# Delta rule of a fused eight-layer kernel: blocks of four steps, packed operands, segments of 64 steps, spread over experts and projections

## The diff under test

A block of the rule covers four time steps instead of two. The preparation folds the dependence within a block into its operands, with all pairs of steps in the block (`gram`, `cross` are 4x4 a block). Keys and the two moved operands are copied by ScalarE into tiles where the 8 channels lie side by side. A quarter's 256 steps are loaded in four segments of 64, with two buffers, each prepared on its own, and the output of a segment is stored when it ends. A segment has 12 units: 4 of preparation and 8 of two blocks. Of the 48 units 36 go to the experts and 12 to the projections, which run in two passes of two chunks. In the output stage they go to eight slots a pair.

```diff
-                l1f_experts(nc, k, x, w, w1_high, w1_rest, n_all, gates, scratch, part)
-                l2_project(nc, k, x, cuts, n_all, scratch, H, HD, EPS, part)
+                with Stage(nc, f"l2r{part}") as st:
+                    rule = DeltaRule(nc, st, scratch, part - 1) if part else None
+                    l1f_experts(nc, k, x, w, w1_high, w1_rest, n_all, gates, part, rule)
+                    l2_project(nc, k, x, cuts, n_all, scratch, H, HD, EPS, part, rule)
...
-    BLOCKS = S // 2
-    RING = 8
-    GROUP = 4
+    L = 4
+    SEGMENTS = 4
+    T = S // SEGMENTS
+    BLOCKS = T // L
+    RING = 4
+    GROUP = 2
     PRE = 4
-    SLOTS = PRE + GROUPS
+    UNITS = PRE + BLOCKS // GROUP
...
+        def dots(out, other, gap):
+            w = L - gap
+            diagonal = out[:, :, :, :].rearrange("p b i j -> p b (i j)")[:, :, gap:gap + (w - 1) * (L + 1) + 1:L + 1]
+            then(nc.vector.tensor_tensor(tmp(HD, w), k4[:, :, :, 0:w], other[:, :, :, gap:L], ALU.mult))
+            then(nc.vector.tensor_reduce(diagonal, tmp(HD, w).rearrange("p d b j -> p b j d"), AX.X, ALU.add))
...
+            for gap in range(1, L):
+                dots(self.gram, k4, gap)
...
         elif step == 1:
+            for gap in range(L):
+                dots(self.cross, qr[:, 0:HD, :, :], gap)
         elif step == 2:
+            for i in range(L - 1):
+                w = L - 1 - i
+                then(nc.vector.tensor_tensor(tmp(2 * HD, w), mu[:, :, :, i:i + 1].to_broadcast([P, 2 * HD, B, w]),
+                                             spread(self.gram, i, i + 1, 2 * HD), ALU.mult))
+                op = nc.vector.tensor_tensor(mu[:, :, :, i + 1:L], mu[:, :, :, i + 1:L], tmp(2 * HD, w), ALU.subtract)
...
         else:
+            for i in range(1, L):
+                w = L - i
+                then(nc.vector.tensor_tensor(tmp(2 * HD, w), mu[:, :, :, i:i + 1].to_broadcast([P, 2 * HD, B, w]),
+                                             spread(self.cross, i, i, 2 * HD), ALU.mult))
+                op = nc.vector.tensor_tensor(qr[:, :, :, i:L], qr[:, :, :, i:L], tmp(2 * HD, w), ALU.add)
...
+    def block(self, dve, segment, b):
...
+        nc.vector.tensor_tensor(prod[:, :, :, :, 0:HD].rearrange("p t a v k -> p (t a) v k"), bcast(terms[:, 0, :, :], 1, 2 * L),
+                                bcast(self.moved[:, t, :, :].rearrange("p t a k -> p (t a) k"), 2, HD),
                                 ALU.mult).then_inc(self.products_ready, 1)
...
+        nc.vector.tensor_tensor(terms[:, 1:L + 1, :, :], bcast(rows[:, HD:2 * HD, t].rearrange("p v t -> p t v"), 3, HD),
+                                bcast(self.keys[:, t, :], 2, HD), ALU.mult).then_inc(self.outer_ready, 1)
...
+    def assist(self, act, unit):
+        segment, u = divmod(unit, self.UNITS)
...
+        if u == self.PRE - 2:
+            act.wait_ge(self.own_ready, segment + 1)
+            self.nc.scalar.activation(self.keys[:, :, :], self.kk[segment % 2][:, :, :].rearrange("p d t -> p t d"),
+                                      ACT.Copy).then_inc(self.keys_packed, 1)
...
-    ST = 4
+    ST, PASSES, CH = 2, 2, 4
+    UNITS = 6
...
+                for trip in range(PASSES):
+                    t2 = trip * ST
...
+                    for s in streams:
+                        norm_dve_centre(nc, dve, ns, t2 + s + 1, chunk_at(x, part * CH + trip * ST + s), bank[s][0][:, :], cen[s][:, :])
+                    if rule:
+                        rule.advance(dve, CH * 9 + trip * UNITS + 0)
+                    for s in streams:
+                        norm_dve_vareps(nc, dve, ns, t2 + s + 1, bank[s][1][:, :], vareps[s][:, :], 1e-5)
+                    if rule:
+                        rule.advance(dve, CH * 9 + trip * UNITS + 1)
...
-    SLOTS = 2 + FT
+    SLOTS = 4 + FT
```

More of the change, by code:

```diff
@@ L1481, in store @@
[L1481 to L1500, removed]
+        HD, T, L, B = self.HD, self.T, self.L, self.BLOCKS
@@ new lines, in __init__ @@
+        self.kk = [st.sbuf(f"k{n}", [P, HD, T]) for n in range(2)]
+        self.rows = [st.sbuf(f"rows{n}", [P, 4 * HD, T]) for n in range(2)]
+        self.beta = [st.sbuf(f"beta{n}", [P, T]) for n in range(2)]
+        self.moved = st.sbuf("moved", [P, T, 2, HD])
+        self.keys = st.sbuf("keys", [P, T, HD])
+        self.ring = st.sbuf("ring", [P, self.RING * L, 2, HD, HD + 1])
+        self.terms = st.sbuf("terms", [P, 2, L + 1, HD, HD])
+        self.gram = st.sbuf("gram", [P, B, L, L])
@@ new lines, in __init__ @@
+        self.cross = st.sbuf("cross", [P, B, L, L])
+        self.k_loaded, self.v_loaded, self.q_loaded, self.beta_loaded = (
+            [st.sem(f"{n}_loaded{m}") for m in range(2)] for n in ("k", "v", "q", "beta"))
+        self.stored = st.sem("o_stored")
+        self.pre_step = st.sem("pre_step")
+        self.own_ready = st.sem("own_ready")
+        self.pre_ready = st.sem("pre_ready")
+        self.keys_packed = st.sem("keys_packed")
+        self.moved_packed = st.sem("moved_packed")
@@ new lines, in __init__, with by_dim @@
+        self.placed = st.sem("placed")
+        self.products_ready = st.sem("products_ready")
+        self.errors_ready = st.sem("errors_ready")
+        self.outer_ready = st.sem("outer_ready")
+        self.state_ready = st.sem("state_ready")
+        self.pre_marks = 0
+    def by_dim(self, name, d, segment):
+        rows = self.scratch[name][self.part][d * self.H:(d + 1) * self.H, :].rearrange("h (g n) -> (h g) n", g=self.BG)
+        return rows[:, segment * self.T:(segment + 1) * self.T]
@@ new lines, in load @@
+    def load(self, sp, segment):
+        HD, n = self.HD, segment % 2
+        if segment >= 2:
+            sp.wait_ge(self.stored, (segment - 1) * HD * 16)
+        sp.dma_start(self.beta[n][:, :], self.by_dim("beta", 0, segment)).then_inc(self.beta_loaded[n], 16)
+        for d in range(HD):
+            sp.dma_start(self.kk[n][:, d, :], self.by_dim("k", d, segment)).then_inc(self.k_loaded[n], 16)
+        for d in range(HD):
+            sp.dma_start(self.rows[n][:, HD + d, :], self.by_dim("v", d, segment)).then_inc(self.v_loaded[n], 16)
+        for d in range(HD):
+            sp.dma_start(self.rows[n][:, 2 * HD + d, :], self.by_dim("q", d, segment)).then_inc(self.q_loaded[n], 16)
@@ new lines, in store, with prepare, tmp @@
+    def store(self, sp, segment):
+        sp.wait_ge(self.outer_ready, (segment + 1) * self.BLOCKS)
+        for d in range(self.HD):
+            sp.dma_start(self.by_dim("o", d, segment), self.rows[segment % 2][:, 3 * self.HD + d, :]).then_inc(self.stored, 16)
+        if segment + 1 == self.SEGMENTS:
+            sp.wait_ge(self.stored, self.SEGMENTS * self.HD * 16)
+    def prepare(self, dve, segment, step):
+        nc, HD, L, B = self.nc, self.HD, self.L, self.BLOCKS
+        n, loads = segment % 2, (segment // 2 + 1) * 16
+        kk, rows, beta = self.kk[n], self.rows[n], self.beta[n][:, :]
+        by_block = lambda a: a.rearrange("p d (b j) -> p d b j", j=L)
+        k4, mu, qr = by_block(kk[:, :, :]), by_block(rows[:, 0:2 * HD, :]), by_block(rows[:, 2 * HD:4 * HD, :])
+        room = self.ring[:, :, :, :, :].rearrange("p t a v k -> p (t a v k)")
+        ch = Chain(dve, self.pre_step, 0, 0)
+        ch.n = self.pre_marks
+        def tmp(d, w):
+            return room[:, 0:d * B * w].rearrange("p (d b j) -> p d b j", d=d, j=w)
@@ new lines, in prepare @@
+        self.pre_marks = ch.n
+    def block(self, dve, segment, b):
+        nc, HD, L = self.nc, self.HD, self.L
+        m = segment * self.BLOCKS + b
+        slot, cur, rows = b % self.RING, m % 2, self.rows[segment % 2]
+        t = slice(b * L, (b + 1) * L)
+        terms, prod = self.terms[:, cur, :, :, :], self.ring[:, slot * L:(slot + 1) * L, :, :, :]
+        dve.wait_ge(self.state_ready, m + 1)
+        if b == 0:
+            dve.wait_ge(self.moved_packed, (segment + 1) * 2)
+        nc.vector.tensor_tensor(prod[:, :, :, :, 0:HD].rearrange("p t a v k -> p (t a) v k"), bcast(terms[:, 0, :, :], 1, 2 * L),
+                                bcast(self.moved[:, t, :, :].rearrange("p t a k -> p (t a) k"), 2, HD),
@@ L1546, in block @@
                                 ALU.mult).then_inc(self.products_ready, 1)
-        dve.wait_ge(self.products_ready, b + 1)
-        dve.wait_ge(self.placed, b // self.GROUP + 1)
-        nc.vector.tensor_reduce(self.ur[:, :, t].rearrange("p v t -> p t v"), prod, AX.X,
+        dve.wait_ge(self.products_ready, m + 1)
+        dve.wait_ge(self.placed, m // self.GROUP + 1)
+        nc.vector.tensor_reduce(rows[:, :, t].rearrange("p (a c v) t -> p t a c v", a=2, c=2)[:, :, :, 1, :], prod, AX.X,
                                 ALU.add).then_inc(self.errors_ready, 1)
-        dve.wait_ge(self.errors_ready, b + 1)
@@ L1566, in place, with advance @@
-    def place(self, act, slot):
-        g = slot + 1 - self.PRE
-        if not 0 <= g < self.GROUPS:
-            return
+    def advance(self, dve, unit):
```

(205 more changed lines are left out.)

231 lines of the change are left out of this document (55 added, 176 removed).

## The program it belongs to

```python
def step(Sm, inp):                       # one of 256 steps in a sequence
    qi, ki, vi, bi = inp
    Sk = jnp.einsum('bhkv,bhk->bhv', Sm, ki)
    upd = ki[..., :, None] * (vi - Sk)[..., None, :]
    Sm = Sm + bi[..., None, None] * upd
    oi = jnp.einsum('bhkv,bhk->bhv', Sm, qi)
    return (Sm, oi)
...
x = rmsnorm(hidden_states, ln1)
q = l2norm(jax.nn.silu(x @ Wq).reshape(B, S, H, dk))
k = l2norm(jax.nn.silu(x @ Wk).reshape(B, S, H, dk))
v = jax.nn.silu(x @ Wv).reshape(B, S, H, dk)
beta = jax.nn.sigmoid(x @ Wb)
o = delta_rule(q, k, v, beta).reshape(B, S, D)
h = hidden_states + o @ Wo
y = rmsnorm(h, ln2)
h = h + jax.nn.silu(y @ Wg) * (y @ Wu) @ Wd
```

## Baseline

| what | value |
|---|---|
| time, median of 3 runs | 6375.72 us |
| the profiled execution: its time, its span | 6386.19 us, 6384.3 us |
| busy: PE, DVE, ACT, POOL | 5277.5, 3823.3, 2375.6, 1017.1 us |
| three experts-and-projections stretches that carry the rule | 3031 to 3444, 3444 to 3857, 3857 to 4270 us, about 413 each |
| the last two of eight pairs of the output, without the rule | 4681 to 4747 us |
| preparation of the rule in one quarter, L1509 to L1536, sum of VectorE's means | 39.9 us |
| one VectorE multiplication of 128x512 (L1836, L1987) | 0.68 us |

### Profiler output for the unedited kernel

One profiled execution on the slowest core, in us unless ns is written; L12 is line 12 of the kernel. 1 busy time (PEld: TensorE's weight loads), 2 busy tenths in 40 slices (PEclk: granted clock), 3 DMA queues, 4 the chain that ended last, 5 costly groups with the idle time before them and its releaser, 6 DMA issues. The chain is left out here.

```text
span 6384.3 us, 68881 instructions
## 1 busy us (share of the span) xinstructions
PE 5277.5 (83%) x22652; PEld 3029.6 (47%) x22652; DVE 3823.3 (60%) x7223; ACT 2375.6 (37%) x4011; POOL 1017.1 (16%) x1443
## 2 busy tenths in 40 slices
PE   7989898887888888498887877855578999997998
PEld 3444444453444444365554545432234555554554
DVE  5555555564554544512996978968854454445666
ACT  4656555513444444053332333321123444442221
POOL 2222222203122222111111111110002000000000
PEclk9989898978999998598897988967788999998999
DMA  1000000000000000000001001010000000000000
GB/s 47 1 1 1 1 1 1 2 0 4 0 0 0 0 0 30 0 2 22 20 1 48 1 14 34 1 60 7 7 15 10 0 0 0 0 0 11 0 0 27
DMA packets 31088, 58.44 MB, mean 9 GB/s; under 512 B 4017, under 2 KB 21297, under 8 KB 30001
## 3 DMA queue, kind: packets, MB, share of 16 engines
q1 hardware_dynamic: 30896, 56.12, 2.6%
HBM read 34.61 MB, written 21.50 MB: 9 GB/s over the span
## 5 line engine op out<-in xcount | busy, mean ns | idle before, releaser
L1715 PE MATMUL l1e_ps<-l1e_hg,l1f_w 128*128 128x512 f32 x1152 | 524.0, 598 | 8.0 <-ACT l1e_hg L1644 8.0
L211 PE MATMUL l1e_ps<-l1e_n_high,l1f_w_high 128*128 128x512 f32 x576 | 268.3, 466 | 216.8 <-ACT l1e_hg L1644 164.5
L1633 POOL TENSOR_TENSOR x<-x,l1e_wy 128x512 f32<-128x512 f32 x144 | 229.4, 1593 | 1276.6 <-DVE l1e_wy L1678 1172.7
L1644 ACT ACTIVATE l1e_hg<-l1e_ps,l1f_w 128x512 f32<-128x512 f32 x576 | 364.8, 685 | 31.0 <-PE l1e_ps L213 25.6
L1715 PEld LDWEIGHTS l1e_ps<-l1e_hg,l1f_w 128*128 128x128 f32 x1152 | 222.3, 193 | 234.3 <-issue 221.3
L517 POOL TENSOR_TENSOR l0a_ga<-l0a_ga,l0a_y 128x512 f32<-128x512 f32 x128 | 168.8, 1318 | 799.3 <-ACT l0a_ga L430 661.1
L2463 PE MATMUL l3a_ps<-l3a_qe,l3a_key 128*128 128x512 f32 x512 | 264.8, 599 | 16.5 <-ACT l3a_negT L2287 16.5
L979 DVE TENSOR_REDUCE l1a_mx<-l1a_ps 128x2 f32<-128x512 f32 (+1 forms) x384 | 232.4, 680 | 72.5 <-PE l1a_ps L1083 72.5
L360 PE MATMUL l0a_ps<-l0a_y,l0a_w 128*128 128x512 f32 x512 | 240.0, 614 | 18.1 <-ACT l0a_h L426 15.2
L212 PE MATMUL l1e_ps<-l1e_n_rest,l1f_w_high 128*128 128x512 f32 x576 | 251.2, 436 | 0.0
L213 PE MATMUL l1e_ps<-l1e_n_high,l1f_w_rest 128*128 128x512 f32 x576 | 250.8, 435 | 0.0
(11 more groups left out here) (532 smaller groups left out, 11747.8 us busy)
## 6 DMA issues: line engine op xcount, KB each, us to landing
x<-in_x SPq DMA_DIRECT2D x1, 4096.0 KB, 12.1
l2a_v_scratch<-l2p_v SPq DMA_DIRECT2D x16, 256.0 KB, 2.4
l2a_q_scratch<-l2p_q SPq DMA_DIRECT2D x16, 256.0 KB, 3.7
l2a_k_scratch<-l2p_k SPq DMA_DIRECT2D x16, 256.0 KB, 4.3
l2o_o<-l2a_o_scratch SPq DMA_DIRECT2D x16, 256.0 KB, 3.2
out_xt<-x SPq DMA_DIRECT2D x1, 4096.0 KB, 11.1
l0a_w<-in_l_attention SPq DMA_DIRECT2D x1, 3098.0 KB, 10.2
l1e_rec_k<-l2a_k_scratch SPq DMA_DIRECT2D x24, 128.0 KB, 2.3
```

The source lines that it names most:

```text
L211: nc.tensor.matmul(out, lh, rh, start=start, stop=False)
L1633: nc.gpsimd.tensor_tensor(xs, xs, wy[:, n % 2, :], ALU.add).then_inc(summed, 1)
L1644: nc.scalar.activation(hg[:, n % 2, j, :], bank[j][:, :], ACT.Gelu_apprx_tanh, bias=b1[:, e, j:j + 1]).then_inc(hg_ready, 1)
L1715: mm = nc.tensor.matmul(bank[4 + n % 2][:, :], w2[:, e, j, :], hg[:, n % 2, j, :], start=j == 0, stop=j == FT - 1)
```

## Measured

New time over old: 0.9744, so faster.

The kernel after took 6214.07 us (median of 3, 6212.99 to 6218.77) against 6375.72: a ratio of 0.9744, 95% interval 0.9722 to 0.9766. The profiled execution took 6212.99 us, its span 6211.3.

What follows compares the result with a forecast made beforehand. The prediction took VectorE to set the pace of the experts that carry the rule. Experts -216, projections +189 and output -50 summed to -77, so 6298 us, between 6225 and 6370.

Steps and rivals of the forecast that it cites:

- VectorE's rule falls from 306 to 255 us a quarter: VectorE's delta-rule time a quarter: four-step blocks 161 us, preparation 85 to 100, together about 255 against about 306.
- The projections took 62 us, and the experts' 268 are 72 less than now: Bases before: projections 62 us a quarter; experts with the rule saving 72 in three quarters, -216; projections +189.
- about 80: Projections in two passes of two streams without the rule: about 80 us, counted as +18 once.
- about 120: Projections in two passes with twelve units of the rule: about 120 us, counted as +57 three times.
- Experts about 268 us: Experts carrying the rule: two blocks plus own instruction 5.8 us, below an expert's 7.0; only preparing units exceed it.
- Output 355 against 406: Output stage with the last quarter's rule: less rule work and more waits filled, 355 us against 406, -50.
- The way to end slower: Strided short pieces cost 1.8 times as much; preparation near 140 us a quarter stalls experts and ScalarE: +110, 6410 us.

## Review

### Why the prediction was wrong in its size

**The main cause of the 162 us.** In the experts of three quarters VectorE, which runs the delta rule beside them, no longer sets the pace; the stage fell from 337.4 to 257.2 us, near the 243 that it takes without the rule. That is 240 us in all; the projections, which took over a quarter of the rule's units, gave 142 back, and the output stage gained 61. Two things make the experts' fall. With the spread over experts and projections alone, old block size and layout kept, the experts took 289 us, but the projections lost more than that gained: the changed stretch of the program took 2036.9 us (in one execution) against 2031.2 before, no gain. With packed four-step blocks but all units left in the experts these took 320 to 323 us and the stretch 1959.6 to 1973.0, a gain of 58 to 72. With both it took 1872.4.

How much of that is the move is less sure, since with all units in the experts the projections still ran in two passes of two chunks. From their lengths without a rule, 84 to 87 us against 73 to 76 before, I estimate that these passes cost 41 to 45 us in the four quarters. With the old projections the cheaper units alone would then have gained 104 to 112 us, and the move with its two passes adds 46 to 55. No run has that combination.

Of the cheaper unit, packing is the larger part: undoing it in the kernel after cost 103 us, going back to two-step blocks 35 us. Added in the other order to the spread alone, packing gave 130 and the four-step block 62. With packed operands the four-step block saves VectorE no busy time (169 us of blocks and 91 of preparation against 209 and 52); what it brings is 9 us less of gaps a quarter and shorter pieces.

**"VectorE's rule falls from 306 to 255 us a quarter": roughly right, but too low.** It fell to 268.5: blocks 169.4, gaps 7.7, preparation 91.4 (forecast 85 to 100). The mis-sized instruction was the sum over five terms, 706 ns for 320 elements where about 0.49 us was allowed; the product of 256 elements took 499 on average where 0.42 was. A time below the range came in spite of this.

**"The projections took 62 us, and the experts' 268 are 72 less than now": this step failed. The projections carry 47 of the 82 us that the sum missed.** I had read the stages' lengths from round times, with a cut at 3381 us. The stage began 13 us earlier, right after the experts' last own instruction (the line L1681), with a sum over the heads' mask (headsum, L1807) as its first. VectorE in order of time, before:

```profile
3367.58 0.74 DVE L1681 TENSOR_SCALAR l1e_wy<-l1e_ps,l1f_w 128x512 f32<-128x512 f32 x1
3373.70 0.37 DVE L1807 TENSOR_REDUCE l2p_headsum<-l2p_heads 128x16 f32<-128x128 f32 x1 [5.37 <-POOL l2p_heads L1776]
...
3443.85 0.43 DVE L205 CAST l1e_n_high<-l_n_all 128x512 fp32r<-128x512 f32 x1 [6.55 <-PEq L46]
```

Cut there, before's experts and projections by busy time, first and second quarter:

```profile
core 0: us, PE busy (x) PEld busy (x) DVE busy (x) ACT busy (x) POOL busy (x), PEclk, DMA share, GB/s
2716.07:2958.13 242.06, 240.06 (x848) 149.25 (x848) 34.16 (x44) 119.41 (x177) 45.52 (x35) 0.99 0.00 1
2958.13:3031.12 72.99, 57.24 (x232) 41.97 (x232) 31.70 (x81) 19.36 (x34) 9.83 (x11) 0.67 0.15 45
3031.12:3368.32 337.20, 267.67 (x848) 164.03 (x848) 314.42 (x582) 116.45 (x209) 59.62 (x35) 0.90 0.03 11
3368.32:3443.85 75.53, 57.38 (x232) 41.75 (x232) 31.70 (x82) 19.36 (x34) 9.82 (x11) 0.66 0.18 56
```

So they took 73 to 76 us. What I forecast for afterwards was good: "about 80" without the rule (85.1 measured) and "about 120" with it (118.5 to 119.3). The loss was +12 once and +43 to +44 three times, 142 us and not 189.

A wrong cut alone only moves time from one stage to the next: the 13 us were in the 350 us of the experts. They dropped out because the saving was not taken from these 350. From 350 to 268 is 82 us and not 72; the 72 is right against 340, near the 337 that the experts did take. 340 and 62 make 402 of a stretch that is 413, so some 10 us were lost in each of three quarters. With 82 the same forecasts add up to -107 and 6269 us. Told that way, the 82 us that the sum missed are 30 from this subtraction, 33 from the experts (below), 11 from the output and 8 from small terms.

**"Experts about 268 us": right in mechanism, 11 us too slow; against the forecast saving of 72, 25 us of the miss.** Measured were 257.9, 256.6 and 257.1 us, 80 less each. The 268 were the 253 us that I had read for a quarter without the rule, 7.0 us an expert, and 15 for preparing units that hold up TensorE. The 15 were about right: the stage now takes 14 more than the first quarter's 242.8. The 253 were 11 too long by the same cut; an expert costs 242/36 = 6.7 us. TensorE's waits for GELU came to 8.3 us. Before, TensorE waited 55 us there, and the granted clock was 0.90; with the waits gone it was 0.98, nearly always the upper of its two levels (2.4 GHz), and TensorE's busy time fell by 23 us with the same matmuls.

**"Output 355 against 406": 11 us of the miss.** The whole output stage fell from 477.3 to 416.2 us, 61 where 50 were forecast. With the old block size and layout in the new slots it took 459.5, so the slots gave 18 and the cheaper work 43. The whole stage before:

```profile
4269.94:4747.27 477.33, 268.99 (x608) 126.69 (x608) 350.43 (x682) 59.46 (x112) 20.40 (x16) 0.75 0.07 20
```

**The way to end slower** was a preparation of 140 us that stalls the experts. It took 91 and did not. With all units left in the experts, two preparing units in some passes, such stalls came: TensorE waited 54.8 us of one quarter there, in four places, for GELUs that stood behind the preparation.

The packed layout's effect is one that the Trainium skill describes: "Vector Engine (DVE) Microarchitecture Reference", section "5.2 Measured stream behaviour on trn2", says that a VectorE port streams at full rate only in runs of at least two adjacent four-byte words that start on an eight-byte boundary, and gives 1.05 ns a column for such runs and 1.7 to 2.5 for single words. The traces agree: 512 elements took 687 ns packed and 1059 ns with the channels apart, 256 took 423 and 604, some 0.7 ns more an element.

### What to carry to other kernels

Cut a stage at the instructions that open and close it, not at round times, and take every stage's saving from the same cut, so that what one base has too much the next has too little. Here one base was 13 us short, most of its neighbour's excess was left out of the sum, and that counted three times.

Work that fills another stage's gaps pays by what it takes out of the one less what it adds to the other. With pieces that took 9 us with the host's own instruction, above TensorE's pass of 6.7, the experts took 48 us a quarter less than before, and the two-pass projections 41 to 44 more than without a rule. With pieces of 6.3 us the experts took 63 to 65 less than with all units in them, and the projections 32 to 34 more. The pass is no sharp limit: with pieces of 7.8 us (four packed blocks of two steps), and VectorE busy for the same 226 us, the experts took 265 us where 6.3 gave 257.

Moving pieces into a stage made of latencies costs less than their length: twelve units, about 62 us of VectorE, lengthened the projections by 34.

### What the hardware did that I had not expected

VectorE additions that began while GpSimd added to x were held up. An addition of 768 elements took 0.96 us in each of the three projections that carry the rule; all nine in the experts, as the one below, began within GpSimd's addition and took 1.93 to 1.94. In order of time, after:

```profile
3308.08 0.96 DVE L1544 TENSOR_TENSOR l2r_rows<-l2r_rows,l2r_ring 128x768 f32<-128x768 f32 x1
```

```profile
3217.14 1.94 POOL L1687 TENSOR_TENSOR x<-x,l1e_wy 128x512 f32<-128x512 f32 x1 [4.99 <-DVE l1e_wy L1732]
3217.96 1.93 DVE L1544 TENSOR_TENSOR l2r_rows<-l2r_rows,l2r_ring 128x768 f32<-128x768 f32 x1
```

It ends 0.81 us after GpSimd's end at 3219.08, as if it had begun only about then. The block's product of 256 elements took 0.42 to 0.43 us in 114 cases and 0.61 on average in the 78 that began so. The Trainium skill's "SBUF — State Buffer", section "SBUF: two separate sides", says that a VectorE instruction with two SBUF inputs and a GpSimd one that reads SBUF lock each other out for a whole instruction; these lines agree. The trace does not show it for every GpSimd instruction: the product of 768 elements below began within the second of two GpSimd instructions of 128x4 and took no longer than elsewhere (0.96 us).

```profile
3312.05 2.78 POOL L1844 TENSOR_TENSOR l2p_rstd<-l2p_vareps,minus_half 128x4 f32<-128x4 f32 x2 [8.71 <-DVE l2p_vareps L1899]
```

```profile
3314.00 0.96 DVE L1558 TENSOR_TENSOR l2r_ring<-l2r_rows,l2r_cross 128x768 f32<-128x768 f32 x1
```

The sum over terms a stride apart does not grow evenly: 192 elements (three terms) took 374 ns, 320 (five terms) 706. No run here tells why.
